# Start-up loads of a fused dequantising feed-forward kernel put in another order, and one group's differences made a unit later

## What was changed

Four things are reordered; no arithmetic is added or dropped, but that one reduction over the scales becomes three.

- SyncE's queue: tile pair 2 of x, gate's scales, the two matrices of tile 4 (b = 8, 9, before on ScalarE's queue), then x 0, the other scales, x 3, x 1, gate's words, x 4, up's words, x 5 to 7.
- VectorE's start: the reduction of the scales by kind, and the maxima of h one step earlier.
- In units 0 and 1 group 0's T3 and T4 come after the four products of `inter`, and group 1's differences leave unit 1.
- Group 1's differences are made one by one in unit u = 2 (VectorE); their high halves (ScalarE) and low halves (GpSimd) go to the end of that unit.

```diff
+            load_x(nc.sync, 2)
+            load_scales(GATE)
+            sp.wait_ge(who_first_held, 1)
+            for b in (8, 9):
+                load_mix(sp, nc.sync, b)
+            load_x(nc.sync, 0)
+            load_scales(UP)
+            load_scales(DOWN)
+            load_x(nc.sync, 3)
+            load_x(nc.sync, 1)
+            load_packed(nc.sync, 0, GATE)
+            load_x(nc.sync, 4)
+            load_packed(nc.sync, 0, UP)
+            for k in (5, 6, 7):
                 load_x(nc.sync, k)
-            for kind, scale in enumerate((gate_s, up_s, down_s)):
...
-            load_x(nc.sync, 4)
-            load_x(nc.sync, 5)
-            load_packed(nc.sync, 0, GATE)
-            load_x(nc.sync, 6)
-            load_packed(nc.sync, 0, UP)
-            load_x(nc.sync, 7)
             load_packed(nc.sync, 0, DOWN)
...
@@ gpsimd, u even @@
-                    if u == 2:
-                        for which in (T1, T2, T3, T4):
-                            hidden_lo(1, which)
                     sums(i, GATE)
                     weights_lo(i, GATE)
                     scale(i, UP, 0)
                     scale(i, UP, 1)
+                    if u == 2:
+                        for which in (T1, T2, T3, T4):
+                            hidden_lo(1, which)
...
@@ scalar @@
-            for b in range(8, 16):
+            for b in range(10, 16):
                 load_mix(act, nc.scalar, b)
...
             inter_hi(0, C12)
+            inter_hi(0, C22)
             hidden_hi(0, T3)
             hidden_hi(0, T4)
-            inter_hi(0, C22)
...
+                if u == 2:
+                    hidden_hi(1, T1)
+                    hidden_hi(1, T2)
                 inter_hi(u, C12)
+                if u == 2:
+                    hidden_hi(1, T3)
+                    hidden_hi(1, T4)
...
@@ vector @@
-            dve.wait_ge(scales_loaded, 16 * 3)
             dve.wait_ge(least_set, 2)
-            nc.vector.tensor_reduce(w_max[:, :], all_scales, AX.X, ALU.max,
-                                    apply_absolute_value=True).then_inc(w_max_done, 1)
+            for kind in (GATE, UP, DOWN):
+                dve.wait_ge(scales_loaded[kind], 16)
+                nc.vector.tensor_reduce(w_max[:, kind:kind + 1], all_scales[:, kind, :], AX.X, ALU.max,
+                                        apply_absolute_value=True).then_inc(w_max_done, 1)
...
-            differences(0, (T1, T2))
+            difference_of(0, T1)
+            difference_of(0, T2)
             inter(0, C12)
-            differences(0, (T3, T4))
+            inter_lo(0, C12)
             inter(0, C22)
-            inter_lo(0, C12)
             inter_lo(0, C22)
+            difference_of(0, T3)
+            difference_of(0, T4)
...
             add_down(0, 5)
-            differences(1, (T1, T2))
             add_down(0, 6)
             inter(1, C12)
             turn(1, DOWN, 0)
             inter_lo(1, C12)
-            differences(1, (T3, T4))
             add_down(0, 7)
...
                 add_down(u - 1, 0)
+                if u == 2:
+                    difference_of(1, T1)
...
                 inter_lo(u, C11)
+                if u == 2:
+                    difference_of(1, T2)
...
                 add_down(u - 1, 4)
+                if u == 2:
+                    difference_of(1, T3)
                 inter(u, C22)
...
                 inter_lo(u, C21)
+                if u == 2:
+                    difference_of(1, T4)
```

More of the change, by code:

```diff
@@ L185, in build @@
         row_made = sem("row_made")
-        scales_loaded = sem("scales_loaded")
+        scales_loaded = [sem(f"scales_loaded{k}") for k in range(3)]
         least_set = sem("least_set")
@@ L326, in load, with load_scales @@
                 load_packed(nc.sync, i, kind)
-            for k in (2, 0, 3, 1):
-                load_x(nc.sync, k)
-            for kind, scale in enumerate((gate_s, up_s, down_s)):
-                sp.dma_start(all_scales[:, kind, 0:SCALES],
-                             scale.rearrange("(p n) k -> p (n k)", p=P)).then_inc(scales_loaded, 16)
-            load_x(nc.sync, 4)
-            load_x(nc.sync, 5)
-            load_packed(nc.sync, 0, GATE)
-            load_x(nc.sync, 6)
-            load_packed(nc.sync, 0, UP)
-            load_x(nc.sync, 7)
+            def load_scales(kind):
+                sp.dma_start(all_scales[:, kind, 0:SCALES],
+                             (gate_s, up_s, down_s)[kind].rearrange("(p n) k -> p (n k)", p=P)
+                             ).then_inc(scales_loaded[kind], 16)
+            load_x(nc.sync, 2)
[12 more added lines that the diff above has]
+            for k in (5, 6, 7):
+                load_x(nc.sync, k)
             load_packed(nc.sync, 0, DOWN)
@@ L584, in _ @@
             keep_half(0, 1, 1)
-            weights_hi(0, GATE, 1)
             keep_half(0, 2, 0)
             keep_half(0, 2, 1)
-            weights_hi(0, GATE, 2)
+            weights_hi(0, GATE, 1)
             keep_half(0, 3, 0)
             keep_half(0, 3, 1)
+            weights_hi(0, GATE, 2)
             keep_half(1, 0, 0)
@@ L655, in _ @@
                 gelu(u, C11)
-                if u == 2:
-                    hidden_hi(1, T1)
                 if more and not even:
@@ L662, in _ @@
                 inter_hi(u, C11)
-                if u == 2:
-                    hidden_hi(1, T2)
                 if more and not even:
@@ L673, in _ @@
                 gelu(u, C22)
-                if u == 2:
-                    hidden_hi(1, T3)
                 inter_hi(u, C22)
                 gelu(u, C21)
-                if u == 2:
-                    hidden_hi(1, T4)
                 if more and even:
@@ L810, in h_units, with difference_of @@
                                         ALU.mult).then_inc(units_ready, 1)
[L812 to L815, removed]
+            def difference_of(j, which):
+                b11, b12, b21, b22 = (raw_of(j, b) for b in (B11, B12, B21, B22))
+                t1, t2, t3, t4 = (difference(t) for t in (T1, T2, T3, T4))
+                if which == T1:
                     dve.wait_ge(h_scaled_done[j], 3)
@@ L819, in differences @@
                     nc.vector.tensor_tensor(t1, b12, b11, ALU.subtract).then_inc(t_done[j], 1)
+                elif which == T2:
                     dve.wait_ge(t_done[j], 1)
                     nc.vector.tensor_tensor(t2, b22, t1, ALU.subtract).then_inc(t_done[j], 1)
[L822 to L826, removed]
+                elif which == T3:
+                    dve.wait_ge(t_done[j], 2)
+                    nc.vector.tensor_tensor(t3, t2, b11, ALU.subtract).then_inc(t_done[j], 1)
+                else:
+                    dve.wait_ge(t_done[j], 2)
+                    dve.wait_ge(h_scaled_done[j], 4)
+                    nc.vector.tensor_tensor(t4, b21, t2, ALU.subtract).then_inc(t_done[j], 1)
             def hidden_lo(j, which):
@@ L874, in _ @@
                                     ALU.mult).then_inc(w_diagonal_done, 1)
+            largest_h(0, 1)
             shift(0, GATE, 0)
@@ L887, in _ @@
             turn(0, GATE, 0)
-            largest_h(0, 1)
+            largest_h(0, 2)
             scale(0, GATE, 1)
             turn(0, GATE, 1)
-            largest_h(0, 2)
+            largest_h(0, 3)
+            most_h(0)
             shift(0, UP, 0)
             shift(0, UP, 1)
-            largest_h(0, 3)
-            most_h(0)
             mask(0, UP)
@@ L1136, in _ @@
                     if n == 1 and i == 1:
-                        turn_max(w_max[:, :], 3, w_max_done, 1, w_max_turned)
+                        turn_max(w_max[:, :], 3, w_max_done, 3, w_max_turned)
                     if n == 2 and i == 0:
```

## The program it belongs to

```
w = weights[itok]                                # (32, 64, 64), picked from 200
h = einsum('bct,bcd->bdt', x, w)                 # 2048 tokens x 512
Wg, Wu, Wd = 4-bit codes -> LUT value * scale of each block of 32
gate, up = h @ Wg.T, h @ Wu.T                    # 2048 x 4096
out = x + (gelu_tanh(gate) * up) @ Wd.T
```

## Where the time went without the edit

| | |
|---|---|
| median of 3 | 974.41 us |
| profiled execution | 976.54 us, span 974.7 us, granted clock 0.998 |
| TensorE (PE) busy | 955.7 us, 98% |
| VectorE (DVE) busy | 772.2 us, 79% |
| GpSimd (POOL) busy | 424.0 us, 44% |
| ScalarE (ACT) busy | 391.8 us, 40% |
| chain that ended last | PE 91%, DVE 3%, POOL 2%, issue 2%, DMA 1%, ACT 1% |

### One profiled run, no edit

The page is one execution under the profiler, slowest core; times in us unless marked ns, Lnnn a source line. Parts: engine busy times, 40 slices in busy tenths (PEclk is TensorE's granted clock), DMA queues, the critical chain, the costliest instruction groups (busy, mean ns, idle before and its releaser), DMA issues.

```text
span 974.7 us, 12946 instructions
## 1 busy us (share of the span) xinstructions
PE 955.7 (98%) x4516; PEld 447.8 (46%) x4516; DVE 772.2 (79%) x1036; ACT 391.8 (40%) x636; POOL 424.0 (44%) x369
## 2 busy tenths in 40 slices
PE   5999899999999999999999999999999999999998
PEld 5844344444444444444444444444444444444443
DVE  3979798887968878697887869788786978879556
ACT  1583444343343434344343434434343443433421
POOL 5459674351724435172443517244351734436000
PEclk9999999999999999999999999999999999999999
DMA  9300101010010101001010100101010010100013
GB/s 254 44 12 13 20 15 12 12 24 12 12 24 13 12 13 23 12 12 23 13 13 12 24 12 12 21 15 12 12 24 12 12 21 16 12 1 0 1 41 133
DMA packets 143362, 23.93 MB, mean 25 GB/s; under 512 B 138626, under 2 KB 138626, under 8 KB 143298
## 3 DMA queue, kind: packets, MB, share of 16 engines
q1 hardware_dynamic: 142130, 22.57, 13.4%
q0 software_dynamic: 384, 0.39, 0.2%
q10 hardware_dynamic: 784, 0.15, 0.1%
HBM read 18.89 MB, written 4.19 MB: 24 GB/s over the span
## 4 chain that ended last, share of the span: by engine, by line
PE 91%; DVE 3%; POOL 2%; issue 2%; DMA 1%; ACT 1%; ACTq 0%; DVEq 0%; POOLq 0%
PE bank L1062 29%; PE bank L1063 29%; PE bank L1064 29%; PE bank L1046 3%; POOL hidden L428 1%; DMA split<-L_cond_weights 1%; POOL w_lo L409 1%; DVE w_col L770 1%; DVE part L851 1%; DVE split L856 0%; DVE h_full L826 0%; DVE h_full L824 0%; POOL w_row L369 0%; DVE acc L862 0%; DVE part L839 0%
## 5 line engine op out<-in xcount | busy, mean ns | idle before, releaser
L1062 PE MATMUL bank<-hidden,w_hi 128*128 128x512 f16 x888 | 338.2, 381 | 2.7 <-DVE part L851 2.7
L1063 PE MATMUL bank<-hidden,w_hi 128*128 128x512 f16 x888 | 338.1, 381 | 0.0
L1064 PE MATMUL bank<-hidden,w_lo 128*128 128x512 f16 x888 | 337.9, 381 | 0.0
L862 DVE SCALAR_TENSOR_TENSOR acc<-bank,down_unit,acc 128x512 f32<-128x512 f32 x256 | 189.4, 740 | 88.5 <-PE bank L1064 88.5
L1062 PE MATMUL bank<-w_down,split 128*128 128x512 f16 x512 | 194.1, 379 | 2.4 <-DVE acc L862 2.4
L1063 PE MATMUL bank<-w_down,split 128*128 128x512 f16 x512 | 194.1, 379 | 0.0
L1064 PE MATMUL bank<-w_down,split 128*128 128x512 f16 x512 | 194.1, 379 | 0.0
L369 POOL TENSOR_TENSOR w_row<-codes,scale_now 128x512 f32<-128x512 f16 x92 | 108.0, 1195 | 90.9 <-DVE scale_now L744 90.9
L552 ACT ACTIVATE part<-bank 128x512 f32<-128x512 f32 x180 | 103.4, 592 | 105.9 <-PE bank L1064 105.5
L1062 PEld LDWEIGHTS bank<-hidden,w_hi 128*128 128x128 f16 x888 | 87.2, 98 | 109.0 <-DVE part L851 3.2
L1064 PEld LDWEIGHTS bank<-hidden,w_lo 128*128 128x128 f16 x888 | 87.2, 98 | 105.7 <-issue 1.7
(11 more groups left out here) (95 smaller groups left out, 855.3 us busy)
## 6 DMA issues: line engine op xcount, KB each, us to landing
acc<-x SPq DMA_DIRECT2D x8, 512.0 KB, 6.4
packed<-L_ffn_gate_W_packed SPq DMA_DIRECT2D x64, 64.0 KB
packed<-L_ffn_up_W_packed SPq DMA_DIRECT2D x64, 64.0 KB, 2.0
packed<-L_ffn_down_W_packed SPq DMA_DIRECT2D x64, 64.0 KB, 2.3
out<-acc SPq DMA_DIRECT2D x16, 256.0 KB, 2.0
scales<-L_ffn_gate_scales SPq DMA_DIRECT2D x64, 4.0 KB
scales<-L_ffn_up_scales SPq DMA_DIRECT2D x64, 4.0 KB, 2.0
scales<-L_ffn_down_scales SPq DMA_DIRECT2D x64, 4.0 KB, 2.2
```

Source lines behind the costliest of these rows:

```text
L862: nc.vector.scalar_tensor_tensor(tile, down_bank(k), down_unit[:, u % 2:u % 2 + 1], tile, ALU.mult, ALU.add).then_inc(acc_done, 1)
L1062: nc.tensor.matmul(ps, a_hi, b_hi, start=(opens and n == 0), stop=False, skip_group_check=True)
L1063: nc.tensor.matmul(ps, a_hi, b_lo, start=False, stop=False, skip_group_check=True)
L1064: made = nc.tensor.matmul(ps, a_lo, b_hi_for_lo, start=False, stop=(n == len(terms) - 1), skip_group_check=True)
```

## Forecast, written ahead of the run

TensorE was taken to bound the kernel almost everywhere, so only its waits could be won: 974.4 - 2.8 (start) - 2.7 (second unit's wait) + 1.5 (VectorE behind in the third unit) = 970.4 us, range 967.4 to 973.8.

## Measured

The edit cost 0.68% of the run time.

The kernel became slower: 981.66 us (median of 4 runs) against 974.97 us, ratio 1.0068, 95% interval 1.0051 to 1.0085. The forecast was 970.4 us, within 967.4 to 973.8.

What follows compares the result with a forecast made beforehand.

Steps and rivals of the forecast that it cites:

- The start: Kernel start: TensorE begins near 7 us instead of 10.53; 2.8 of the 3.5 us are kept.
- The 2.7 us wait for the second unit's last product of gate and up: Second unit: moving the second group's T3 and T4 from ahead of VectorE's product removes TensorE's wait, minus 2.7 us.
- Low halves in GpSimd come before the fourth unit's products need them, with little to spare: Ahead of the fourth unit: GpSimd's moved low halves are ready in time; no loss was counted for them.
- VectorE falls behind in the third unit, give back 1.5 us: Third unit: about 6.7 us of differences join 25.53 us busy, over 30 in 30; late copies and sums cost 1.5 us.
- The rival named for a slower kernel: Third-unit overload delays high and low halves, TensorE waits some 8 us in the fourth, early start eaten: 977 us; slower 0.10.

## Afterwards

### Why the prediction was wrong

**The main cause.** The kernel became slower because the second group's low halves came too late for the fourth unit: TensorE waited 4.51 us for GpSimd and then ran 12 matmuls at 1.2 GHz, which together turned a lead of 2.2 us into a lag of 4.9. With the four differences still made in the third unit, but T3 and T4 subtracted earlier in it and all high and low halves made right behind them, the kernel took 975.6 us instead of 981.7 (below: the early hand-over). The second cause is the new place of the first group's T3 and T4 behind the four products of gate and up: with these alone put back the kernel took 978.1 us. With both put back, and only the new loads and the new order of the start left, it took 973.3 us, 0.25% less than before.

**The start: right in its sum, with luck in it.** The step was that TensorE begins near 7 us instead of 10.53, and that matrices gathered one by one cost 0.7 of the 3.5 us, so that 2.8 are kept. It began at 7.66 us, 2.87 us earlier, and its first float16 matmul came 2.81 us earlier: the beginning gained less than forecast, and nearly nothing was lost behind it. The two misses cancel.

**The 2.7 us wait for the second unit's last product of gate and up: right.** TensorE has this wait early in its third unit, not in the second as the step had it. The step was that taking T3 and T4 of the second group from ahead of VectorE's product removes this wait. It is gone in the trace after, and the lead rises there by 2.75 us. The move does not need a hand-over at the unit's end: with the early one the wait is gone too.

**"Low halves in GpSimd come before the fourth unit's products need them, with little to spare": this step failed.** It was stated without times, not followed through the three queues. The second group's T2 was ready at 117.08 us, VectorE's last subtraction ended at 130.96 us. ScalarE made T1's and T2's high halves only behind a gelu and a weight half (134.46 to 136.45 us), having idled 4.79 us ahead of that gelu for a sum of VectorE. GpSimd was then on weights' low halves and the scaling up to 140.29 us, while TensorE stood at T2's product from 140.13 us. Two low halves more, and 4.51 us had gone. GpSimd had idled for 7.84 and 10.88 us earlier, so its busy time said nothing of it. By these rows, an estimate that no run tried: without the scaling ahead of them (2.98 us) or with T2's low half ahead of T1's (2.12 us), the wait would have been some 2 to 3 us shorter.

**"VectorE falls behind in the third unit, give back 1.5 us": wrong in the main.** It was counted as 25.53 us busy plus 6.7 us of moved work, over 30 in 30. Measured from 110 to 140 us it was busy for 25.89 us, and for 25.92 us in the 30 us from 107.26 us, which match the old stretch by TensorE's lead. The subtractions cost 1.22, 1.21, 1.21 and 1.75 us there, 5.4 in all, against 6.7 where they stood before. VectorE came into the unit further ahead, rid of T3 and T4, and its other work got shorter: 36 instructions from the second unit's last low half on took 28.6 us instead of 31.6 (summed durations), while GpSimd's four low halves, from 119.7 to 132.5 us before, no longer ran beside them. It was late by 1.1 us at one place that mattered, the sum ahead of ScalarE's gelu, which began 1.64 us earlier than before where TensorE was 2.74 us ahead. With as many subtractions in that unit and an early hand-over, TensorE lost 0.24 us there.

**What the sum left out: the second unit's other wait.** TensorE had to wait for VectorE's first down sum already, about 2.1 us; the prediction had no term for it, although the change puts two subtractions right ahead of that sum. The wait became 4.8 us. In the old order the subtractions ran while ScalarE made high halves; in the new one VectorE idled 2.7 us for the high halves of the products and then ran both, 3.14 us each instead of 1.78 and 1.74. With the old order put back alone, the wait was 2.1 us again.

**What the sum left out: the clock.** A wait was priced at its own length. Behind the 4.77 us wait 8 matmuls started 0.43 us apart instead of 0.22 (1.6 us lost), behind the 4.51 us wait 12 (2.5 us by the lead). Behind the waits of 2.1 and 2.7 us TensorE stayed at 2.4 GHz. So the wait for the down sum, 2.1 us before and 4.8 after, cost three times as much. The Trainium skill, page "TensorE: Matmul & The Clock Gate", section "HAM oscillation — how this bites in real kernels", tells of idle gaps behind which the engine is throttled again to half rate; the granted clock of 0.66 from 140 to 150 us agrees.

**The rival named for a slower kernel was the right one in kind.** It had TensorE waiting in the fourth unit behind late high and low halves, and 977 us, though with VectorE's overload as its root and the gain at the start eaten; it was given 0.10. The chain was there, with 4.51 us of waiting instead of 8. Its root was the order on ScalarE and GpSimd, with 1.1 us of lateness from VectorE, and the start's gain was not eaten.

### What to carry to other kernels

When work is moved later, follow it through every engine's queue to its consumer, by times of the trace: the last engine's start is set by what is programmed ahead of it, and its idle time elsewhere in the unit doesn't help. A filler that stood in the shadow of another engine's step is not free to move behind that step, where it adds its full length. And keep TensorE's waits short: here, waits of 2.1 to 2.7 us cost their length, waits of 4.5 to 4.8 us a third to two thirds as much again.

### What the runs showed of the hardware

**What TensorE's clock costs at the start varies by 1.5 us with the same program.** In the first float16 products TensorE goes from 1.2 to 2.4 GHz: its matmuls start 0.43 us apart, then 0.22. In the changed kernel's trace 8 ran at the slow step, up to 3.3 us behind the first one, and then the clock stayed. In the trace of the kernel with the early hand-over, whose instructions up to there are the same, 12 did, over 4.7 us; then came 32 short float32 matmuls, and behind them 6 more float16 matmuls at the slow step. Its lead at the 25th matmul was 2.70 us, not 4.27. The trace before shows the same 12 and 6, with a granted clock of 0.57 from 48 to 52 us where the changed kernel has 1.00. The changed kernel ran the same 32 float32 matmuls in the same place and kept its clock. For the first rise the starts are the evidence, since the granted clock reads 1.00 from 41 to 45 us in the trace before while matmuls start 0.43 us apart. So the 1.5 us that the trace of the kernel with the new loads alone shows above its 2.75 us is not a gain to count on; its median fell by 2.5 us. The Trainium skill, "TensorE: Matmul & The Clock Gate", section "What's actually happening", has the point of the first transition depend on where the first matmul falls in a window that does not start with the kernel; the 3.3 and 4.7 us show that it varies, not what it depends on.

**The same VectorE subtraction took 1.2 to 3.1 us.** Over 128x1024 in float32 it took 1.21 and 1.22 us while GpSimd idled (107.48 and 123.30 us in the trace after), 1.78 us beside GpSimd's sums, and 3.14 us beside its low halves, which read two operands from SBUF for 2.6 and 3.1 us. Those two subtractions ended 1.1 us behind the end of a low half each (72.52 and 75.58 us, against 73.60 and 76.67). The Trainium skill, "SBUF — State Buffer", section "SBUF: two separate sides", says that the port pair the two engines share is an exclusive lock held for the whole instruction, also against a VectorE instruction with two SBUF inputs; the three durations and the two ends fit that. It makes the place of a subtraction worth more than its count: the four moved ones cost 5.4 us in the third unit and 6.7 in the second.
